# Layer 1's expert tables as steps of the last round

## The chip, the cores and the metric

The kernel runs on one core of one Trainium2 chip. The metric is the device time of one execution in microseconds; the time before is the median of three runs, 2173.02 us (2172.45 to 2176.05). Profiles are of single executions. The core's engines are named PE (TensorE), DVE (VectorE), ACT (ScalarE), POOL (GpSimd) and SP (SyncE, which here only issues transfers).

## What the kernel computes

The input is 4096 tokens of 128 numbers (8 sequences of 512), all in fp32. Two layers run one after the other, and each adds two branches to its input, both fed with the same normalised rows:

```python
xn = _layernorm(x)
x = x + _L0_attn_ref(xn, ...) + _L0_ffn_ref(xn, ...)   # softmax attention; attention with relative positions
                                                       # and 32 experts, 4 for each token
xn = _layernorm(x)
x = x + _L1_attn_ref(xn, ...) + _L1_ffn_ref(xn, ...)   # causal attention with an erf in place of softmax;
return x                                               # a shared expert and 8 experts, 1 for each token
```

Of layer 1, the second branch matters here. Each token goes to the one expert whose router logit is largest:

```python
logits = xf @ router_w
top_idx = jnp.argmax(logits, axis=-1)
top_score = jax.nn.sigmoid(jnp.max(logits, axis=-1))
# for each expert e: w = where(top_idx == e, top_score, 0); xe = xf * w
#                    routed += (silu(xe @ gate[e]) * (xe @ up[e])) @ down[e]
shared = silu(xf @ sh_gate) * (xf @ sh_up) @ sh_down
out = hidden_states + routed + shared
```

## The kernel before

Each engine has its own program, written out by hand, and the programs meet in semaphores. An engine works strictly in the order of its program; a wait holds everything behind it on that engine. The order inside a layer is made by sorting named steps by a written position.

**Layer 1's rounds.** After layer 0's attention and its sorted expert loop, layer 1 runs eight rounds of 512 tokens. `LAYER1` (its names and positions, one list for each engine) is laid out every `PERIOD1 = 27` positions by `layer1_steps`, and each engine goes through its sorted list. A round gathers the rows that layer 0's experts left (POOL), adds and normalises them (DVE), transposes them (PE), runs the causal attention with its erf, and the shared expert. The erf is a chain of ACT functions over 1280 columns (steps `abs`, `ln`, `ext`, `s1`, `s2`, `sq`, `ex2`) and four DVE steps `lap1` to `lap4` behind them. The shared expert is `gate0`, `gate1`, `up0`, `up1` on PE, two products on DVE (steps `up0`, `up1` there too, line 1687) and `down` on PE (line 1223). The attention product is `attv` (line 1229); ACT moves its result out (`o1`), PE transposes it (`fin`, line 1236), DVE adds it to the residual (line 1706).

**Sorting tokens to experts.** In each round PE's `router` and DVE's `top1` choose an expert for each token and add it to running counts, `cums1`. PE's `rank` and DVE's `rank` turn counts into a row number in an expert-sorted buffer in memory, `xs1`: the expert's number times a fixed capacity, plus its rank. ACT scales the rows (`xes`), and POOL writes them there with four indirect transfers (`scatter`, line 698). After the last round `cums1` holds each expert's total.

**The tables.** From the totals, three steps make what the expert loop needs. They alternate between PE and DVE, and both engines have a function `expert_tables(..., n)` for it, with n = 0, 1, 2. Step 0: PE spreads the totals over the accumulator bank `misc`; DVE writes for each expert the first row behind its last token (`tail1_i`, line 1350, counted on semaphore `tail_ready`), then the padded number of rows in tiles of 128 (`width1`). Step 1: PE sums the widths; DVE finds which tiles lie behind which expert (`past1`). Step 2: PE sums those; DVE writes for each of the 40 tiles its expert and its row in `xs1` (`expert1_i`, `place1_i`). DVE counts the end of each step on `table_dve`. Layer 0 has the same three steps, as named steps in its own sorted order; there they share `misc` by turns, and DVE releases it with a copy of one column (line 1535). In layer 1 they stand behind the rounds: PE first waits until `misc` is free for good and until DVE has made the last round's final add (`fin_free`), then does the three steps, each waiting for DVE's answer, with the hand-over on the semaphore `table_pe`.

**The shared accumulator in layer 1.** The steps that write `misc` in the rounds are listed in `MISC1`: `xfT`, `router` and `rank`. Its position in that list is the turn of a step; PE waits on `misc1_free` for the turns before, counts `misc1_full`, and the reader counts `misc1_free`.

**What SP does behind the rounds.** SP's program stands, through the whole of layer 1's rounds, at `zero_tails` (line 503): it waits for `tail_ready`, then writes a tile of zeros behind each of the 8 experts' tokens, waits for all zeros, for all scatters and for the third table, and then loads three groups of four tiles ahead (`load_rows1`, line 561), one group into each of the three buffers of `zin1`.

**The expert loop.** Ten groups of four tiles. PE transposes a group (line 1251), DVE copies it out (line 1721), PE multiplies it by its experts' gate and up weights (line 1262), ACT and DVE make the product, PE transposes that (line 1272) and multiplies by the down weights (line 1283), DVE copies the result out, POOL scatters it back to token order (line 705). At the end SP loads the results and DVE makes the last sums.

Of the kernel before, what the change touches and what calls it, by code (L numbers as in the profile page):

```python
# [18 lines left out]
P = 128  # L19
TT = 4  # L20
# [5 lines left out]
E1 = 8  # L26
# [111 lines left out]
            + tuple(("scatter", at) for at in (26.7, 30.6, 33.1, 37)),  # L138
}


def layer1_steps(engine, rounds):

    got = []
    for r in range(rounds):
        seen = {}
        for what, at in LAYER1[engine]:
            seen[what] = seen.get(what, -1) + 1
            got.append((PERIOD1 * r + at, (what, r, seen[what])))
    return [step for at, step in sorted(got)]  # L150


def order_of(steps, names):

    return {step: i for i, step in enumerate(s for s in steps if s[0] in names)}


def build(nc, io, out):
# [6 lines left out]
    RING2 = order_of(steps, ("prob",))  # L165
    NORM = order_of([s for s in steps if s[2] == 2], ("stats", "ln2_stats"))
    PROJ = order_of(steps, ("proj",))
    MISC1 = order_of(order1["PE"], ("xfT", "router", "rank"))
    SIDE1 = order_of(order1["PE"], ("xn1T", "v1l", "vs"))
    SIDE2 = order_of(order1["PE"], ("xeT", "fin"))  # L170
    xs0 = nc.dram_tensor("xs0", (CAP * E0 + P, P), F32, kind="Internal").ap()
# [4 lines left out]
    with ctx:  # L176
# [127 lines left out]
        def sem(name):  # L304
            return ctx.enter_context(nc.semaphore(name))
# [42 lines left out]
        attention_done = sem("attention_done")  # L348
        experts_loaded = sem("experts_loaded")
        ffn_loaded = sem("ffn_loaded")  # L350
        table_pe = sem("table_pe")
        table_dve = sem("table_dve")
        tail_ready = sem("tail_ready")
        zeroed = sem("zeroed")
# [559 lines left out]
        def _(pe):  # L914
# [229 lines left out]
            for what, r, n in order1["PE"]:  # L1144
                if what == "xn1T":
                    pe.wait_ge(xn1_ready, r + 1)
                    side1_turn(what, r)
                    for t in range(TT):
                        ins = pe.transpose(pair[:, 0, t * P:(t + 1) * P], xn1[:, r % 2, t, :], ident[:, :])
                    ins.then_inc(side1_full, 1)  # L1150
                elif what == "xfT":
                    pe.wait_ge(z1_ready, r + 1)
                    misc1_turn(what, r)
                    for t in range(TT):
                        ins = pe.transpose(misc[:, t * P:(t + 1) * P], z1[:, t, :], ident[:, :])
                    ins.then_inc(misc1_full, 1)
                elif what == "qk":
                    i = gate_turn(r, 0)
                    pe.wait_ge(side1_free, SIDE1["xn1T", r, 0] + 1)
                    gates_turn(i)  # L1160
                    pe.matmul(ring2[:, i % 2, :], w_l1[:, 0, :], xn1T[:, :], start=True, stop=True).then_inc(gates_full, 1)
                elif what == "v1l":
                    side1_turn(what, r)
                    for t in range(TT):
                        ins = pe.matmul(pair[:, 0, t * P:(t + 1) * P], xn1T[:, t * P:(t + 1) * P], w_l1[:, 1, :],
                                        start=True, stop=True)
                    ins.then_inc(side1_full, 1)
                elif what == "router":
                    misc1_turn(what, r)
                    for t in range(TT):  # L1170
                        ins = pe.matmul(misc[:, t * E1:(t + 1) * E1], xfT[:, t * P:(t + 1) * P], w_rt[:, :],
                                        start=True, stop=True)
                    ins.then_inc(misc1_full, 1)
                elif what in ("sim", "simb"):
                    pe.wait_ge(q1_ready, r + 1)
                    for jt in ((0, 1) if what == "sim" else (2, 3)):
                        i = up_turn(r, jt)
                        ups_turn(i)
                        pe.matmul(ring1[:, i % 2, 0:T - jt * P], k1T[:, jt * P:(jt + 1) * P], q1T[:, jt * P:T],
                                  start=True, stop=True).then_inc(ups_full, 1)  # L1180
                elif what in ("gate0", "gate1"):
                    a = int(what == "gate1")
                    i = gate_turn(r, 1 + a)
                    pe.wait_ge(misc1_free, MISC1["xfT", r, 0] + 1)
                    gates_turn(i)
                    pe.matmul(ring2[:, i % 2, :], gate_up[:, E1, a * P:(a + 1) * P], xfT[:, :], start=True, stop=True)\
                        .then_inc(gates_full, 1)
                elif what == "xeT":
                    pe.wait_ge(misc1_free, MISC1["xfT", r, 0] + 1)
                    if r:  # L1190
                        pe.wait_ge(fin_free, r)
                    for t in range(TT):
                        ins = pe.transpose(pair[:, 1, t * P:(t + 1) * P], xfT[:, t * P:(t + 1) * P], ident[:, :])
                    ins.then_inc(side2_full, 1)
                elif what == "rank":
                    pe.wait_ge(cums1_ready, r + 1)
                    misc1_turn(what, r)
                    pe.matmul(misc[:, 0:TT * E1], below[:, :], mask1[:, :, :].rearrange("p t e -> p (t e)"),
                              start=True, stop=False)
                    pe.matmul(misc[:, 0:TT * E1], ones[:, :], cums1[:, 0:TT, :].rearrange("p t e -> p (t e)"),  # L1200
                              start=False, stop=True).then_inc(misc1_full, 1)
                elif what in ("up0", "up1"):
                    a = int(what == "up1")
                    i = up_turn(r, 4 + a)
                    ups_turn(i)
                    pe.matmul(ring1[:, i % 2, :], gate_up[:, E1, (2 + a) * P:(3 + a) * P], xfT[:, :],
                              start=True, stop=True).then_inc(ups_full, 1)
                elif what == "vs":
                    pe.wait_ge(v1_ready, r + 1)
                    side1_turn(what, r)  # L1210
                    for jt in range(TT):
                        ins = pe.matmul(pair[:, 0, jt:TT], v1[:, r % 2, jt, :],
                                        cols[:, C_HALF:C_HALF + 1].to_broadcast([P, TT - jt]), start=jt == 0, stop=jt == TT - 1)
                    ins.then_inc(side1_full, 1)
                elif what == "resid":
                    pe.wait_ge(side1_free, SIDE1["xn1T", r, 0] + 1)
                    if r:
                        pe.wait_ge(o1_ready, r)
                    pe.matmul(acc[:, :], ident[:, :], xn1T[:, :], start=True, stop=False).then_inc(resid_done, 1)
                elif what == "down":  # L1220
                    for a in range(2):
                        pe.wait_ge(ups_free, up_turn(r, 4 + a) + 1)
                        ins = pe.matmul(acc[:, :], down_w[:, E1, a * P:(a + 1) * P], hm[:, a, :], start=False, stop=False)
                    ins.then_inc(hm_used, 1)
                elif what == "attv":
                    pe.wait_ge(v1_ready, r + 1)
                    pe.wait_ge(erf_ready, r + 1)
                    for jt in reversed(range(TT)):
                        ins = pe.matmul(acc[:, jt * P:T], v1[:, r % 2, jt, :], la[:, LAP[jt]:LAP[jt + 1]],
                                        start=False, stop=jt == 0)  # L1230
                    ins.then_inc(down_full, 1)
                elif what == "fin":
                    pe.wait_ge(o1_ready, r + 1)
                    pe.wait_ge(xes_ready, r + 1)
                    for t in range(TT):
                        ins = pe.transpose(pair[:, 1, t * P:(t + 1) * P], o1[:, t * P:(t + 1) * P], ident[:, :])
                    ins.then_inc(side2_full, 1)

            pe.wait_ge(misc1_free, len(MISC1))
            pe.wait_ge(fin_free, rounds)  # L1240
            for n in range(3):
                expert_tables(E1, TILES1, cums1[:, TT, :], width1, past1, n).then_inc(table_pe, 1)
                pe.wait_ge(table_dve, 4 + n)
            of_group1 = {}
            for s in range(SORT1 + 3):
                if s < SORT1:
# [43 lines left out]
        def _(dve):  # L1290
# [310 lines left out]
            for what, r, n in order1["DVE"]:  # L1601
# [55 lines left out]
                elif what == "rank":  # L1657
# [7 lines left out]
                        dve.wait_ge(scattered1, r * TT * 16)  # L1665
                    dve.tensor_scalar(xes[:, :, P:ROW1].bitcast(I32), ids_first[:, :, :], float(T * r), None, ALU.add)
                    dve.tensor_copy(slots1[:, :], slot1f[:, :]).then_inc(rows1_ready, 1)
                elif what in ("sim", "simb"):
                    if r:
                        dve.wait_ge(lz_used, r)  # L1670
# [35 lines left out]
                    dve.tensor_tensor(acc_all[:, r, :, :], acc_all[:, r, :, :], tiles(pair[:, 1, :]), ALU.add)\  # L1706
                        .then_inc(fin_free, 1)

            for n in range(3):
                dve.wait_ge(table_pe, n + 1)  # L1710
                expert_tables(E1, TILES1, 2 * P, tail1_i, count1, ends1, width1, past1, expert1_i, place1_i, n)
            for s in range(SORT1 + 3):
                if s < SORT1:
                    dve.wait_ge(xinT1_full, s + 1)
# [88 lines left out]
```

## Time and profile before

| | |
|---|---|
| median of the runs | 2173.02 us (2172.45 to 2176.05) |
| the profiled execution | 2178.49 us, its span 2176.7 us |
| busy in the span | PE 1895.7 us (87%), DVE 1353.0 (62%), ACT 1127.2 (52%), POOL 939.6 (43%) |
| mean granted clock of PE in the span | 0.947 |

All times of the rows are microseconds from the start of the span of that one execution. A busy share is a mean over stages that have different limits. The chain of waits is the way back from the last instruction: at each point it names what the work there waited for last. A timeline row is one instruction or several of one line, with the idle time of the engine just before it in brackets and what ended it. In a row of windows PEclk is the granted clock: 1.00 is 2.4 GHz and 0.50 is 1.2 GHz.

### The profile page before, as it was taken

Reading aid. Unit: us, or ns where it says so; the run is one execution under the profiler, and the core shown is the slowest. Engines: PE = TensorE matmul, PEld = TensorE weight load, DVE = VectorE, ACT = ScalarE, POOL = GpSimd, SP = SyncE. Lnnn points to the kernel's source line nnn. Section 1 sums busy time; section 2 is a strip of 40 time slices with the busy share of each in tenths; the row PEclk is TensorE's granted clock in tenths of the full one; section 3 lists DMA queues with packets and bytes.
Section 4 is the critical chain, followed back from the end, with each engine's and each line's share of the span. In section 5 each row is a group of like instructions: output and inputs, shape, how many; then the busy total and the mean of one; then the engine's idle time right before and its main releaser. Section 6 shows DMA issues by size and latency. Waiting matters only on the chain.

```text
span 2176.7 us, 29137 instructions
## 1 busy us (share of the span) xinstructions
PE 1895.7 (87%) x9518; PEld 1248.9 (57%) x9518; DVE 1353.0 (62%) x2827; ACT 1127.2 (52%) x1956; POOL 939.6 (43%) x1115
## 2 busy tenths in 40 slices
PE   4999899999989998999899999989996794777584
PEld 2665576556656655665566556656663783444353
DVE  5556756675676567656855675666644345888643
ACT  1454555555555555554555555555555342888721
POOL 4332445254433544352535154433623346777224
PEclk9999999999999999999999999999998796888787
DMA  1000000000000000000000000000022772111033
GB/s 47 1 1 6 1 7 12 8 3 11 8 6 3 11 13 1 6 12 9 1 8 12 7 3 11 8 0 4 10 67 77 212 204 81 48 48 47 16 79 108
DMA packets 89711, 66.11 MB, mean 30 GB/s; under 512 B 11405, under 2 KB 81818, under 8 KB 89562
## 3 DMA queue, kind: packets, MB, share of 16 engines
q1 hardware_dynamic: 71866, 39.11, 6.4%
q0 software_dynamic: 10496, 21.58, 3.3%
q10 hardware_dynamic: 7200, 3.54, 0.6%
q8 instruction: 79, 1.29, 0.3%
q14 instruction: 70, 0.57, 0.1%
HBM read 35.67 MB, written 28.53 MB: 29 GB/s over the span
## 4 chain that ended last, share of the span: by engine, by line
PE 62%; DVE 15%; POOL 9%; issue 6%; SPq 4%; ACT 2%; DMA 2%; POOLq 0%; DVEq 0%; ACTq 0%
PE ring L1011 10%; PE acc L1051 10%; PE ring L1034 8%; PE ring L1038 5%; PE ring L1039 5%; PE ring L1040 5%; POOL yg L691 5%; DVE negmax L1478 4%; PE ring L1014 3%; DVE rot_a L1469 2%; DVE rot_b L1470 2%; PE misc L949 2%; SPq L518 2%; POOL xs L698 1%; PE misc L956 1%
## 5 line engine op out<-in xcount | busy, mean ns | idle before, releaser
L1478 DVE TENSOR_REDUCE negmax<-ring 128x1 f32<-128x512 f32 x1024 | 693.6, 687 | 444.9 <-PE ring L1011 250.1
L752 ACT ACTIVATE probs<-ring 128x512 f32<-128x512 f32 x1024 | 604.0, 597 | 609.9 <-PE ring L1040 408.7
L1011 PE MATMUL ring<-kmask,qrep 96*128 96x512 f32 x1024 | 456.0, 445 | 74.0 <-DVE negmax L1478 72.3
L1034 PE MATMUL ring<-qrep,kmask 128*128 128x512 f32 x1024 | 417.5, 408 | 10.5 <-ACT probs L752 8.8
L1011 PEld LDWEIGHTS ring<-kmask,qrep 96*128 96x128 f32 x1024 | 194.0, 189 | 284.8 <-DVE negmax L1478 156.0
L594 POOL TENSOR_TENSOR pool_spare<-neghalf 128x1 f32<-128x1 f32 x64 | 12.4, 194 | 585.4 <-ACT krep L745 583.1
L640 POOL TENSOR_TENSOR rot_a<-rot_a,rot_b 128x512 f32<-128x512 f32 x128 | 163.7, 1279 | 211.5 <-DVE rot_b L1470 211.0
L1051 PE MATMUL acc<-probs,vext 128*9 128x512 f32 x2048 | 250.6, 608 | 0.0
L1034 PEld LDWEIGHTS ring<-qrep,kmask 128*128 128x128 f32 x1024 | 195.6, 191 | 66.7 <-ACT qrep L761 14.8
L645 POOL TENSOR_TENSOR u_lo<-rot_a,u_hi 128x512 fp32r<-128x512 f32 x128 | 165.7, 1294 | 99.0 <-ACT u_hi L757 99.0
L1014 PE MATMUL ring<-pos_hi,u_hi 128*128 128x512 f32 x512 | 203.9, 398 | 0.0
L1038 PE MATMUL ring<-u_hi,pos_hi 128*128 128x512 f32 x512 | 203.0, 396 | 0.0
L1039 PE MATMUL ring<-u_hi,pos_lo 128*128 128x512 f32 x512 | 202.5, 396 | 0.0
L1040 PE MATMUL ring<-u_lo,pos_hi 128*128 128x512 f32 x512 | 201.4, 393 | 0.0
L634 POOL TENSOR_SCALAR kmask<-krep,headmask 128x512 fp32r<-128x512 f32 x256 | 173.2, 693 | 0.0
L691 POOL DMA_INDIRECT yg<-ys,slots x128 | 134.6, 1052 | 46.7 <-issue 38.4
L663 POOL DMA_INDIRECT xs<-xk,slots x128 | 128.1, 1000 | 48.7 <-issue 29.4
L757 ACT ACTIVATE u_hi<-rot_a 128x512 fp32r<-128x512 f32 x128 | 80.6, 629 | 103.7 <-POOL rot_a L640 103.7
L1051 PEld LDWEIGHTS acc<-probs,vext 128*9 128x9 f32 x2048 | 43.9, 90 | 130.4 <-issue 113.1
L1040 PEld LDWEIGHTS ring<-u_lo,pos_hi 128*128 128x128 f32 x512 | 96.2, 188 | 23.8
L1039 PEld LDWEIGHTS ring<-u_hi,pos_lo 128*128 128x128 f32 x512 | 96.1, 188 | 22.5
L1038 PEld LDWEIGHTS ring<-u_hi,pos_hi 128*128 128x128 f32 x512 | 97.0, 190 | 20.6
(307 smaller groups left out, 2763.8 us busy)
## 6 DMA issues: line engine op xcount, KB each, us to landing
ys<-y_tm SPq DMA_DIRECT2D x40, 256.0 KB, 2.6
zin<-xs SPq DMA_DIRECT2D x120, 64.0 KB, 2.1
zin<-xs SPq DMA_DIRECT2D x40, 66.0 KB, 1.9
zin<-xs ACTq DMA_DIRECT2D x40, 64.0 KB, 2.4
xs<-zeros SPq DMA_DIRECT2D x33, 64.0 KB, 1.6
x_in<-in_x SPq DMA_DIRECT2D x8, 256.0 KB, 2.8
xs<-xk,slots POOLq DMA_INDIRECT x128, 2.3
yg<-ys,slots POOLq DMA_INDIRECT x128, 2.6
```

Of the source, the lines that this page charges most:

```text
L634: ins = pool.tensor_scalar(kmask[:, HG * (g % 3) + h, :], krep[:, :], headmask[:, h:h + 1], 1.0, ALU.mult, ALU.mult)
L645: pool.tensor_tensor(u_lo[:, u_of(g), n, :], rot_a[:, k % 2, :], u_hi[:, u_of(g), n, :].bitcast(F32), ALU.subtract).then_inc(ulo_ready, 1)
L691: pool.indirect_dma_start(yg[:, b, k, t, :], None, ys0, bass.IndirectOffsetOnAxis(slots0[:, r, c:c + 1], 0),).then_inc(gathered[b][k // 3] ...
L752: act.activation(probs[:, i % NPROB, :], ring2[:, i % 2, :], ACT.Exp, scale=float(HD) ** -0.5).then_inc(ring2_free, 1)
L1011: ins = pe.matmul(ring1[:, r % 2, :], qrep[0:96, g % 3, t * P:(t + 1) * P], kmask[0:96, HG * (g % 3) + h, :], start=True, stop=not rel(g))
L1014: ins = pe.matmul(ring1[:, r % 2, :], u_hi[:, u_of(g), h, t * P:(t + 1) * P], pos_hi[:, :], start=False, stop=True)
L1034: ins = pe.matmul(ring2[:, r % 2, :], kmask[:, HG * (g % 3) + h, at_keys], qrep[:, g % 3, :], start=True, stop=not rel(g))
L1038: pe.matmul(ring2[:, r % 2, :], pos_hi[:, at_keys], u_hi[:, u, h, :], start=False, stop=False)
L1039: pe.matmul(ring2[:, r % 2, :], pos_lo[:, at_keys], u_hi[:, u, h, :], start=False, stop=False)
L1040: ins = pe.matmul(ring2[:, r % 2, :], pos_hi[:, at_keys], u_lo[:, u, h, :], start=False, stop=True)
L1051: ins = pe.matmul(acc[32 * h:32 * h + HD + 1, :], vext[:, KIND[g], n, HG * HEADS_OF[g] + h, :], probs[:, (g * 16 + HG * n + h) % NPROB, :] ...
L1478: dve.tensor_reduce(negmax[:, g % 2, t, h:h + 1], ring1[:, r % 2, :], AX.X, ALU.max, negate=True).then_inc(ring1_free, 1)
```

## The change

The three table steps of layer 1 become steps of the last round in PE's and DVE's sorted orders, at positions 28.6, 29.6 and 31 on PE (behind `up1`, ahead of `down`) and 28.8, 29.8 and 31.2 on DVE (behind `rank`, ahead of the products `up0` and `up1`). They take turns in `misc` like the other steps of `MISC1`: PE waits for `table_dve` and for its turn, counts `misc1_full`, and DVE, when it has written its part, releases the bank with a copy of one column, as in layer 0. The steps behind the rounds and the semaphore `table_pe` are gone. SP's program is the same: its waits for `tail_ready` and for `table_dve` are met when the moved steps count them.

```diff
+TABLES1 = {"PE": (28.6, 29.6, 31), "DVE": (28.8, 29.8, 31.2)}
...
         for what, at in LAYER1[engine]:
             seen[what] = seen.get(what, -1) + 1
             got.append((PERIOD1 * r + at, (what, r, seen[what])))
+        if r == rounds - 1:
+            for n, at in enumerate(TABLES1.get(engine, ())):
+                got.append((PERIOD1 * r + at, ("table", r, n)))
     return [step for at, step in sorted(got)]
...
-    MISC1 = order_of(order1["PE"], ("xfT", "router", "rank"))
+    MISC1 = order_of(order1["PE"], ("xfT", "router", "rank", "table"))
...
-        table_pe = sem("table_pe")
...
+                elif what == "table":
+                    pe.wait_ge(table_dve, 3 + n)
+                    pe.wait_ge(misc1_free, MISC1[what, r, n])
+                    expert_tables(E1, TILES1, cums1[:, TT, :], width1, past1, n).then_inc(misc1_full, 1)
...
             pe.wait_ge(misc1_free, len(MISC1))
             pe.wait_ge(fin_free, rounds)
-            for n in range(3):
-                expert_tables(E1, TILES1, cums1[:, TT, :], width1, past1, n).then_inc(table_pe, 1)
-                pe.wait_ge(table_dve, 4 + n)
...
+                elif what == "table":
+                    dve.wait_ge(misc1_full, MISC1[what, r, n] + 1)
+                    expert_tables(E1, TILES1, 2 * P, tail1_i, count1, ends1, width1, past1, expert1_i, place1_i, n)
+                    dve.wait_ge(table_dve, 4 + n)
+                    dve.tensor_copy(spare[:, :], neghalf[:, 0:1]).then_inc(misc1_free, 1)
...
-            for n in range(3):
-                dve.wait_ge(table_pe, n + 1)
-                expert_tables(E1, TILES1, 2 * P, tail1_i, count1, ends1, width1, past1, expert1_i, place1_i, n)
```

## Rows read from the trace of the kernel before

**Rows 1.** The page: busy us, share of the span and instructions of each engine.

```profile
PE 1895.7 (87%) x9518; PEld 1248.9 (57%) x9518; DVE 1353.0 (62%) x2827; ACT 1127.2 (52%) x1956; POOL 939.6 (43%) x1115
```

**Rows 2.** Chain of waits, 2040 to 2082: start us, duration us, what.

```profile
2058.74 4.62 PE acc L1229 x8
...
2065.27 0.70 DVE acc_all L1706
...
2066.10 0.20 PE misc L929 x2
...
2066.42 0.17 DVE tail_i L1350
...
2067.10 0.38 SPq L503
...
2071.51 1.82 DMA xs<-zeros
...
2073.82 0.36 SPq L561
...
2077.81 1.81 DMA zin<-xs
2079.67 1.12 PE ring L1251 x4
2080.78 1.71 PE ring L1262 x2
```

**Rows 3.** Timeline behind the last round: start us, us, engine, line, out<-in, count.

```profile
2070.24 0.17 DVE L1367 TENSOR_SCALAR place_i<-past 1x40 int32<-1x40 f32 x1
...
2077.41 1.09 PE L1251 MATMUL ring<-ident,zin 128*128 128x128 f32 x4 [7.54 <-DMA zin<-xs]
...
2078.82 0.68 DVE L1721 COPY xinT<-ring 128x512 f32<-128x512 f32 x1
```

**Rows 4.** Windows: us, busy us (instructions) by engine, PEclk, DMA share, GB/s.

```profile
core 0: us, PE busy (x) PEld busy (x) DVE busy (x) ACT busy (x) POOL busy (x), PEclk, DMA share, GB/s
2045.00:2050.00 5.00, 2.59 (x6) 0.68 (x4) 0.69 (x1) 4.93 (x5) 2.87 (x3) 1.00 0.16 54
2050.10:2063.00 12.90, 4.26 (x8) 2.28 (x8) 5.97 (x4) 5.38 (x5) 0.00 (x0) 0.50 0.00 0
2063.80:2067.00 3.20, 0.93 (x8) 0.59 (x8) 1.20 (x5) 2.01 (x4) 0.00 (x0) 1.00 0.00 0
2067.20:2084.00 16.80, 7.28 (x21) 4.50 (x22) 2.91 (x13) 0.00 (x0) 0.00 (x0) 0.50 0.36 90
2084.30:2090.00 5.70, 5.70 (x19) 2.73 (x18) 2.90 (x6) 1.83 (x4) 0.00 (x0) 1.00 0.30 70
2090.00:2140.00 50.00, 50.00 (x270) 34.31 (x269) 26.46 (x52) 13.44 (x25) 24.92 (x27) 1.00 0.22 60
```

**Rows 5.** Timeline of the last round, 2045 to 2056.

```profile
2045.52 2.07 PE L1223 MATMUL acc<-hm,down_w 128*128 128x512 f32 x4
...
2045.72 0.69 DVE L1687 TENSOR_TENSOR hm<-sg,ring 128x512 f32<-128x512 f32 x1 [1.03 <-PE ring L1206]
...
2047.75 0.96 POOL L698 DMA_INDIRECT xs<-xes,slots  x1 [0.30 <-issue]
...
2051.77 1.49 DVE L1692 SCALAR_TENSOR_TENSOR la<-ls,lt 128x1280 f32<-128x1280 f32 x1 [5.35 <-ACT ls L872]
...
2053.36 1.49 DVE L1696 SCALAR_TENSOR_TENSOR la<-ls,la 128x1280 f32<-128x1280 f32 x1
...
2055.57 1.49 DVE L1700 TENSOR_TENSOR la<-la,lp 128x1280 f32<-128x1280 f32 x1 [0.72 <-ACT lp L883]
```

**Rows 6.** DMA issues from 2040 to 2090: count, median us to landing.

```profile
xs<-xes,slots POOLq DMA_INDIRECT x4, 2.3
```

**Rows 7.** Timeline of layer 0's table steps.

```profile
1658.34 0.18 DVE L1350 TENSOR_TENSOR tail_i<-misc,room 1x32 int32<-1x32 f32 x1 [0.54 <-PE misc L930]
...
1659.44 0.15 DVE L1535 COPY spare<-neghalf 128x1 f32<-128x1 f32 x1
...
1664.04 0.15 DVE L1535 COPY spare<-neghalf 128x1 f32<-128x1 f32 x1
```

## The prediction

> **What bounds the kernel now.** I read the page first. TensorE is busy 87% of the span [rows 1], but that average joins three parts with different limits, and the change touches only the joint between the eight rounds of layer 1 and the sorted expert loop behind them. So the chain of waits comes next, cut to that joint [rows 2]. Read it downwards. The last round's attention product runs on PE from 2058.74, its result is added to the residual on DVE from 2065.27 (0.70, so to 2065.97), and only then the chain passes through the tables: PE counts at 2066.10, DVE writes the tail rows at 2066.42, SP issues zeros from 2067.10, the last of them goes out at 2071.51 and takes 1.82 to land, SP issues the first load at 2073.82, and PE works again at 2077.41 [rows 3]. From the end of the round to the first transposes nothing but tables, zeros and loads is on the chain. After it, the windows show PE busy 50.00 of 50.00 us in the expert loop [rows 4], so that loop starts when its first rows are there and takes as long as PE needs; it holds no fixed time of day that would swallow an earlier start. Last, the timeline of the round itself [rows 5] shows what each engine has free where the new steps are put.
>
> **What goes away.** The three table steps of layer 1 leave the stretch behind the round. PE's wait for the final add stays, and the first thing behind it is now the transposes of the first row group. In the profiled run the first table matmul after that wait starts at 2066.10 and the first transpose at 2077.41 [rows 2, 3]: 11.31 us between them, if the loads have landed by then.
>
> Have they? PE meets table step 0 where it now starts the shared expert's down product, 2045.52 [rows 5]. DVE's tail row comes 2066.42 - 2066.10 = 0.32 later, 2045.84. The first load is issued 2073.82 - 2066.42 = 7.40 after the tail row, with the zeros' landing in between: 2053.24. The eighth load goes out at 2077.81 and lands 1.81 later, 13.2 after the tail row: 2059.0. Eight issues span 3.99 us (0.57 each), so the third group's four land near 2061.3. The other two conditions of SP are met sooner: the last scatter starts at 2047.75, takes 0.96 and 2.3 from issue to landing [rows 5, 6], 2051.0 at most, and the third table ends near 2050.4 (next part). PE wants the rows at 2066.1, so the first two groups have 7 us in hand and the third nearly 5 and its own later turn. SP has nothing else to issue there, so no queue is held up by the early zeros and loads; POOL's scatters, four at a time when nothing else moves data (DMA share 0.16 [rows 4]), share the transfer engines with them and have the same slack.
>
> A small second term: the second group's transposes at 2079.67 waited for their load (2077.81 + 1.81 = 2079.62), though the copy that they need otherwise ended at 2078.82 + 0.68 = 2079.50 [rows 2, 3]. With the rows already there, 0.1 us less.
>
> **What is added in the round.** Three PE steps (twelve small matmuls), three DVE steps, and behind each DVE step a copy of one column that releases the accumulator. The chain as it ran behind the round took from 2066.10 to 2070.24 + 0.17 = 2070.41, 4.31 us. The copy is known from layer 0, 0.15 [rows 7]; I take 0.2 with its start, three times 0.6. So 4.9 us, from 2045.52 to 2050.4. PE ran most of that chain at half clock [rows 4], so it is no low estimate.
>
> Behind the steps on DVE, in its order, stand the two products of the shared expert (up0 and up1, 0.69 each) and the first erf step lap1. Before, the products ended at 2045.72 + 0.69 = 2046.4 and DVE then sat idle 5.35 us until ScalarE's square came; lap1 ran at 2051.77 [rows 5]. That idle time is the cover. Now: 2050.4 + 2 x 0.72 = 2051.85, and lap1 starts at about 2051.95, 0.2 late. Who waits for that: lap2 follows 1.59 behind lap1, and after lap2 DVE sat idle 0.72 again until ScalarE's exponential [rows 5]. So a delay of lap1 up to about 0.6 is absorbed, the next step starts at 2055.57 as before, and the round's end does not move. The cost is nothing; without that cover it is one us for each us over. The bounds: layer 0's three steps, between much other work, took from 1658.34 to 1664.04 + 0.15 = 5.85 [rows 7], counted from DVE's first instruction; with 0.32 ahead of it that is 6.2, ends at 2051.7 and brings lap1 1.5 late, +0.9. Below nothing there is no gain, as ScalarE's chain is untouched and sets 2055.57. I take 0, as these steps meet an emptier stretch.
>
> PE's own queue: down now stands behind the table steps and waits for up0 and up1, 2051.2 and 2051.9. It took 2.07 at full clock; at half clock 4.2, so it ends by 2055.5 at worst, before the attention product at 2058.74. No one else waits for it. PE waits inside the tables, but nothing behind them there but down. One semaphore goes and SP's waits are the same; nothing to price.
>
> **The clock.** PE works at half clock from 2067.2 to 2084.0 (granted 0.50, 1.2 GHz) and at 1.00 (2.4 GHz) after 2084.3 [rows 4]. So the tail's first 6.8 us from 2077.41 run at half. In them PE has two sets of transposes (1.09 and 1.12 [rows 2, 3]) and the gate and up products from 2080.78 [rows 2], together some 5.6 us of work at half clock. If all of that ran at full clock it would save 2.8; the row for 2063.8 to 2067.0, granted 1.00 after the attention product, makes that thinkable. The other way: the attention product started at 2058.74 at 0.50 and full clock came between 2063.0 and 2063.8, 4.3 to 5.1 later, whereas in the tail it came 3.3 to 3.5 after 2080.78, so 1.8 us more at half, +0.9, can be bad luck. I take 0: the new tail follows a pause in which PE is busy 0.93 of 3.20 us, much like the old one.
> The Trainium skill (TensorE: Matmul & The Clock Gate, "Part 1: The HAM clock gate") says that the array is throttled by default and that activity releases it. By that rule a tail close behind the attention product could start released; by it the sum would be 2158.8 instead of 2161.6. The trace agrees as far as 0.50 with PE busy 4.26 of 12.90 us and 1.00 with 5.70 of 5.70 go.
>
> **The sum.** -11.31 - 0.1 + 0 + 0 = -11.4 us. The profiled execution took 2178.49 (span 2176.7), which is 5.5 above the median of the runs, 2173.02; no term depends on that surplus, so I take the difference from the median: 2161.6.
>
> **The rivals.**
> 1. The tables overrun their cover. For it: DVE is in order and the margin is only 0.5 us. Against: the pieces are measured at half clock. Layer 0's pace gives +0.9, 2162.5, and twice that overrun 2163.5. Chance 0.08.
> 2. The tail starts at full clock: -2.8 more, 2158.8. For it the granted 1.00 at 2063.8; against it the pause with little work behind that. Chance 0.05.
> 3. It does less than it says: only the tables leave the path and zeros and loads still run behind the round, because SP reaches them late. Then 4.3 are saved, 2168.7, just at the edge of no change. Against it: SP's issue at 2067.10 stands 0.68 behind the tail row, so SP was waiting for it and for nothing else. Chance 0.03.
> 4. The other side, slower. DVE stands still in the new steps, each waiting for PE, while ScalarE's results are ready. lap1 can be late by 0.6 for nothing and by 12.0 for a draw; beyond that the kernel is slower. The tables would have to end near 2062.3, 16.8 us after their start instead of 4.9, each hand-over 4 us longer. If they took 21, lap1 would come 16.2 late, 15.6 past cover, 2173.02 - 11.4 + 15.6 = 2177.2. For it: PE's step sits behind up1 and resid, and DVE's queue behind PE's step. Against: both stand ahead of down in PE's order, which started at 2045.52, and wait for nothing of DVE's later work. Chance 0.04.
>
> **How the numbers follow.** Forecast 2161.6 with 0.80. Its own range takes -0.9 to +0.9 for the clock, +0.9 for the cover, and the spread of the runs before (2172.45 to 2176.05): 2160 to 2164. Reaching to rivals 1 and 2: 2159.0 to 2165.0. Two parts in a thousand, 4.3 us, is about what can be told from no change. Faster holds the forecast, rivals 1 and 2 and a third of rival 3, 0.80 + 0.08 + 0.05 + 0.01 = 0.94; the rest of rival 3 is no change, 0.02; rival 4 is slower, 0.04.
>
> **What would show it.** In the chain of waits of the changed kernel the final add of the last round is followed directly by PE's transposes, with no zeros and no load between. SP's eight zeros stand near 2046.5 and the first load near 2053, both counted with the round where it was. On DVE the table steps end by 2050.5, lap1 starts within 0.6 of its old distance from ScalarE's square, and the third erf step still waits for ScalarE. The forecast is wrong if the third erf step comes late behind lap2, if PE's first transposes wait for a load, or if the granted clock in the tail's first 7 us is not near 0.50.

## The result and the profile after

The changed kernel takes 2164.09 us in the median (2162.34 to 2166.25), the kernel before 2173.02: ratio 0.9952, 95% interval 0.9938 to 0.9966, that is 7 to 13 us less. The forecast was 2161.6. The profiled execution of the changed kernel took 2163.03 us, its span 2161.2.

The profiled spans differ by 15.5 us, more than the medians (8.9), so the first thing to find is which part of this belongs to the change. The change begins in the last round, behind ACT's last scaled row (step `xes`). That row starts at 2042.8 in the profile before and at 2039.5 in the one after: 3.3 us of the difference lie ahead of any changed instruction. From there to the end of the span it is 133.9 us before and 121.7 after, 12.2 less. This stretch is what the profiles below are compared by.

The chain of waits of the changed kernel behind the erf (start us, duration us, what), where [rows 2] stood:

```profile
2053.84 1.50 DVE la L1713
...
2055.48 4.10 PE acc L1237 x8
2059.60 1.15 ACT o L897 x4
...
2060.79 0.66 PE pair L1244 x4
2061.45 0.83 issue
2062.28 0.95 PE ring L1256 x4
...
2064.36 1.09 PE ring L1256 x4
2065.45 3.41 PE ring L1267 x4
```

The final transposes are followed by 0.83 us (in the timeline below, DVE's final add) and then by PE's transposes of the first row group. No zeros and no load are left on the chain. Before, 12.14 us lay between the final add's start and those transposes (2065.27 to 2077.41 [rows 2, 3]).

The timeline of the changed kernel in the last round, to be read against [rows 5]:

```profile
2042.37 0.23 PE L933 MATMUL misc<-cums,ones 128*32 128x8 f32 x2
...
2042.70 0.15 DVE L1355 TENSOR_TENSOR tail_i<-misc,room 1x8 int32<-1x8 f32 x1 [3.16 <-PE misc L934]
...
2043.39 4.81 SPq L507 DMA_DIRECT2D xs<-zeros  x8
...
2047.01 0.15 DVE L1677 COPY spare<-neghalf 128x1 f32<-128x1 f32 x1
...
2047.12 1.29 DVE L1697 TENSOR_TENSOR hm<-sg,ring 128x512 f32<-128x512 f32 x2
2047.86 3.78 PE L1231 MATMUL acc<-hm,down_w 128*128 128x512 f32 x4 [1.43 <-DVE hm L1697]
...
2048.50 1.49 DVE L1702 SCALAR_TENSOR_TENSOR la<-ls,lt 128x1280 f32<-128x1280 f32 x1
...
2049.99 30.00 SPq L565 DMA_DIRECT2D zin<-xs  x28
...
2052.31 1.49 DVE L1710 TENSOR_TENSOR la<-la,lp 128x1280 f32<-128x1280 f32 x1 [0.72 <-ACT lp L887]
...
2061.49 0.69 DVE L1716 TENSOR_TENSOR acc_all<-acc_all,pair 128x512 f32<-128x512 f32 x1 [6.15 <-PE pair L1244]
2062.28 0.94 PE L1256 MATMUL ring<-ident,zin 128*128 128x128 f32 x4 [0.83 <-issue]
```

The tables run from 2042.37 to 2047.16. DVE's idle time ahead of the first erf step, 5.35 us before, is gone: tables and the two products fill it. But the third erf step (2052.31) still waits 0.72 us for ACT, the same 0.72 as in [rows 5], so the round is not longer. The first load goes out at 2049.99, 12.3 us before PE wants it (that row counts 28 loads over 30 us; those behind the first twelve belong to groups behind the three loaded ahead).

Windows of the changed kernel (columns as in [rows 4]):

```profile
2047.80:2055.40 7.60, 3.78 (x4) 1.17 (x4) 6.58 (x6) 4.45 (x4) 0.00 (x0) 0.71 0.38 94
2055.40:2060.00 4.60, 4.08 (x8) 2.15 (x8) 0.00 (x0) 0.40 (x2) 0.00 (x0) 0.63 0.24 59
2062.20:2066.00 3.80, 2.58 (x9) 1.81 (x10) 1.41 (x6) 0.00 (x0) 0.00 (x0) 0.53 0.07 12
2066.00:2070.00 4.00, 4.00 (x7) 1.71 (x6) 0.92 (x2) 0.60 (x1) 0.00 (x0) 0.59 0.33 82
2070.00:2075.00 5.00, 5.00 (x19) 2.51 (x19) 2.43 (x6) 1.44 (x3) 0.00 (x0) 1.00 0.22 48
```

PE still begins the expert loop near half clock, 0.53 and 0.59 for its first 7.8 us, as it did before.

### The profile page after: what moved, and what is told of

Same layout as the page of the kernel before. It is cut to its first block, busy times and chain, and to the rows that moved or that the text cites. A ratio compares the mean times of both kernels' runs of the same rounds, so it can differ in the third digit from the quotient of the medians.

```text
span 2161.2 us, 29142 instructions
## 1 busy us (share of the span) xinstructions
PE 1891.8 (88%) x9518; PEld 1247.9 (58%) x9518; DVE 1354.2 (63%) x2830; ACT 1126.9 (52%) x1956; POOL 937.2 (43%) x1115
## 4 chain that ended last, share of the span: by engine, by line
PE 60%; DVE 15%; POOL 11%; issue 7%; SPq 3%; ACT 2%; DMA 2%; POOLq 0%; DVEq 0%; ACTq 0%
PE ring L1015 10%; PE acc L1055 10%; PE ring L1038 8%; POOL yg L695 6%; PE ring L1042 5%; PE ring L1043 5%; PE ring L1044 5%; DVE negmax L1483 5%; PE ring L1018 3%; DVE rot_a L1474 2%; DVE rot_b L1475 2%; PE misc L953 2%; SPq L522 2%; POOL xs L702 1%; PE misc L960 1%
## 5 line engine op out<-in xcount | busy, mean ns | idle before, releaser
L1038 PE MATMUL ring<-qrep,kmask 128*128 128x512 f32 x1024 | 416.5, 407 | 10.6 <-ACT probs L756 8.8
L598 POOL TENSOR_TENSOR pool_spare<-neghalf 128x1 f32<-128x1 f32 x64 | 12.3, 192 | 585.0 <-ACT krep L749 582.9
```

The source lines that it names most:

```text
L1038: ins = pe.matmul(ring2[:, r % 2, :], kmask[:, HG * (g % 3) + h, at_keys], qrep[:, g % 3, :], start=True, stop=not rel(g))
```

## The experiments

Theory: the gain is the stretch of zeros and first loads, 11 us, that hung on the first table step; the tables themselves are hidden in DVE's idle time, and hidden only there. Rivals: the tables' own time is a part of the gain; the place in the round does not matter; a part of the gain is paid back elsewhere.

Single executions of one kernel spread by several us, so for each run the profiled stretch stands beside the timed ratio:

| kernel | last xes starts | span | from one to the other | timed ratio to before |
|---|---|---|---|---|
| before | 2042.8 | 2176.7 | 133.9 | |
| before again (e9) | 2040.8 | 2173.7 | 132.9 | 0.9991 (0.9978 to 1.0005) |
| changed | 2039.5 | 2161.2 | 121.7 | 0.9952 (0.9938 to 0.9966) |
| changed again (e5) | 2036.1 | 2157.6 | 121.5 | 0.9960 (0.9946 to 0.9973) |
| changed, third (e10) | 2047.1 | 2167.9 | 120.8 | 0.9942 (0.9926 to 0.9958) |
| e1, zeros held | 2042.2 | 2176.1 | 133.9 | 0.9997 (0.9987 to 1.0007) |
| e2, only the first table | 2039.5 | 2168.0 | 128.5 | 0.9994 (0.9982 to 1.0006) |
| e6, the same again | 2037.4 | 2166.1 | 128.7 | 0.9975 (0.9965 to 0.9985) |
| e3, tables ahead of lap3 | 2046.7 | 2174.0 | 127.3 | 0.9966 (0.9950 to 0.9981) |
| e4, extra matmuls | 2043.3 | 2160.0 | 116.7 | 0.9911 (0.9891 to 0.9931) |
| e7, early row groups | 2048.0 | 2163.4 | 115.4 | 0.9916 (0.9900 to 0.9932) |
| e8, both | 2040.7 | 2154.8 | 114.1 | 0.9922 (0.9906 to 0.9938) |

**e1: the tables in the round, the zeros held back.** SP works in order, so this wait holds the zeros and, behind them, the loads.

```diff
+            sp.wait_ge(fin_free, rounds)
             zero_tails(E1, tail1_i, xs1, ROW1, 2 + E0 + E1, 2)
```

> The tables are steps of the last round as in the changed kernel, but SP waits for the last final add before it sends the zeros, so zeros and first loads stand behind the round again. Theory (the gain is the zeros' and loads' stretch behind the round, which hung on the first table step alone): zeros 0.4 us behind the final add, the last issued 4.4 later and landed 1.8 later, first load 0.5 later, four loads landed 3.6 later: PE's first transposes some 10.7 us behind the add, the gain over the kernel before shrinks to 0.7 us (about 2172.3). Rival (rival 3 of the prediction: taking the tables off the path is worth 4.3 us by itself): 2168.7.

Measured: 0.9997, which is the theory's 0.7 us but with an interval (0.9987 to 1.0007) that can't tell it from nothing, and the stretch 133.9, to the tenth that of the first profile before. The chain of waits of e1:

```profile
2065.12 0.70 DVE acc_all L1717
...
2066.34 0.37 SPq L507
...
2070.71 1.60 DMA xs<-zeros
...
2072.80 0.36 SPq L565
...
2076.79 3.23 DMA zin<-xs
2080.06 1.12 PE ring L1257 x4
```

Behind the final add come the zeros and the loads, as in [rows 2], only without tables among them. PE's timeline in e1:

```profile
2076.50 1.09 PE L1257 MATMUL ring<-ident,zin 128*128 128x128 f32 x4 [11.42 <-DMA zin<-xs]
```

The first transposes come 11.38 us behind the final add's start, against 12.14 before: 0.8 less, near the theory's 0.7. It is lost again at the second group, whose last load took 3.23 us to land against 1.81 in [rows 2] (why stays open); its transposes come 14.94 behind the add, against 14.40 before. So taking the tables off the path by itself leaves nothing in the stretch, and rival 3's 4.3 us is refuted: steps 1 and 2 had always run beside the zeros. The gain comes from sending the zeros, and the loads behind them, early.

**e2 and e6: only step 0 in the round.**

```diff
-TABLES1 = {"PE": (28.6, 29.6, 31), "DVE": (28.8, 29.8, 31.2)}
+TABLES1 = {"PE": (28.6, 60, 61), "DVE": (28.8, 60, 61)}
```

> Only table step 0 is in the round, steps 1 and 2 stand behind the final transposes. Theory: zeros go out early and land early, but the first load waits for the third table: steps 1 and 2 end about 2.3 us behind the final add, the four loads land 4.0 later, so PE's first transposes come 6.2 us later than in the changed kernel, and of the gain about 5 us remain (2168). Rival (the zeros are the whole of it and steps 1 and 2 cost nothing): as the changed kernel, 2162 to 2164. Other rival (the loads hang on the tables alone, zeros early are worth nothing): as before, 2173.

The chain of waits of e2:

```profile
2061.28 0.69 DVE acc_all L1716
...
2062.62 0.61 PE misc L940 x2
...
2064.03 0.18 DVE place_i L1372
...
2064.77 0.36 SPq L565
...
2068.76 2.99 DMA zin<-xs
2071.80 1.12 PE ring L1256 x4
```

The zeros are gone from the chain, and steps 1 and 2 are now on it with the loads behind them: the stretch is 128.5, 7.2 longer than the mean of the changed kernel's three (121.3) and 4.9 shorter than the mean of before's two (133.4). That is the theory's 5 us. But the timed ratio said 0.9994, no gain. The two disagree, so the kernel was timed again:

> Only table step 0 in the round, once more: its own stretch of the trace was 5.8 us shorter than before, its timed ratio 0.9994. Theory (the stretch is what counts; the timing was drawn down by chance in the earlier stages): ratio near 0.9975, 0.9965 to 0.9985. Rival (steps 1 and 2 behind the round cost more in undisturbed executions than in the profiled one): 0.999 to 1.000 again.

0.9975, as the theory has it, with the stretch 128.7 again. (The 5.8 us of this expectation are 5.4 by the table, 133.9 less 128.5.) The first timing of e2 is unexplained beyond the spread ahead of the round that the table shows; the two intervals meet only at their edges.

**e3: the tables in the round, but where DVE has no time for them.**

```diff
-TABLES1 = {"PE": (28.6, 29.6, 31), "DVE": (28.8, 29.8, 31.2)}
+TABLES1 = {"PE": (36, 36.1, 36.2), "DVE": (36.4, 36.5, 36.6)}
```

> All three steps are in the round, but on DVE between the second and the third erf step, where DVE has only 0.72 us to spare (on PE behind down). Theory (no cover there, one us for each us): three steps with their hand-overs take 4.7, the third erf step comes 4.0 us late, PE's first transposes too, and of the gain 7.4 us remain (about 2166). Rival (the position in the round does not matter as long as SP can start early): 2162 to 2164, the third erf step within 0.3 us of its place.

The timeline of e3 on DVE:

```profile
2057.28 1.49 DVE L1706 SCALAR_TENSOR_TENSOR la<-ls,la 128x1280 f32<-128x1280 f32 x1
2058.68 0.15 DVE L1355 TENSOR_TENSOR tail_i<-misc,room 1x8 int32<-1x8 f32 x1
...
2063.03 0.17 DVE L1372 TENSOR_SCALAR place_i<-past 1x40 int32<-1x40 f32 x1
...
2063.31 1.49 DVE L1710 TENSOR_TENSOR la<-la,lp 128x1280 f32<-128x1280 f32 x1
```

The third erf step no longer waits for ACT but for the tables. It starts 16.6 us behind the last xes, against 12.8 in the changed kernel: 3.8 late, where 4.0 was expected. The ratio 0.9966 is 7.4 us, as expected, within an interval of 4 to 11; the stretch is 6.0 longer than the changed kernel's mean, of which 3.8 is this delay and the attention product's 4.61 us at half clock (4.08 in the changed kernel's first profile) a part of the rest. The place matters: the tables took 4.70 us here and the cover was 0.72, so about one us was paid for each us over the cover.

**e4: PE kept busy.**

```diff
+                for n, at in enumerate((36, 36.1, 41.5, 46)):
+                    got.append((PERIOD1 * r + at, ("warm", r, n)))
...
+                elif what == "warm":
+                    pe.wait_ge(misc1_free, len(MISC1))
+                    width_w = (512, 512, 256, 256)[n]
+                    pe.matmul(misc[:, 0:width_w], ident[:, :], xn1T[:, 0:width_w], start=True, stop=True)
```

> The changed kernel with four more matmuls on PE in its last round, whose results nobody reads: two of 512 columns between down and the attention product, one of 256 behind the attention product and one of 256 behind the final transposes. Theory (in the changed kernel the attention product and the tail's first 7 us run at half clock because PE idled before): the granted clock stays at 1.00, the attention product takes 2.4 in place of 4.1 to 4.6 us and the tail's first two groups 2.0 to 2.8 us less, so 3.5 to 5 us less than the changed kernel (about 2159). Rival (the clock falls all the same, or the extra matmuls hold up the attention product): no change to 1 us more, 2163 to 2165.

The timeline of e4 on PE:

```profile
2051.22 3.78 PE L1238 MATMUL acc<-hm,down_w 128*128 128x512 f32 x4 [1.42 <-DVE hm L1704]
...
2054.80 3.00 PE L1216 MATMUL misc<-xn1T,ident 128*128 128x512 f32 x4
...
2059.28 2.40 PE L1244 MATMUL acc<-la,v 128*128 128x128 f32 x8 [1.48 <-DVE la L1720]
...
2066.67 1.98 PE L1274 MATMUL ring<-gate_up,xinT 128*128 x4
```

The attention product takes 2.40 in place of 4.08 and the first gate and up products 1.98 in place of 3.62 (a timeline row's duration). The windows show what the engine did:

```profile
2051.00:2056.00 5.00, 4.78 (x6) 2.18 (x7) 3.75 (x4) 4.97 (x4) 0.00 (x0) 0.50 0.31 81
2056.00:2060.00 4.00, 2.52 (x7) 1.05 (x6) 2.98 (x2) 0.08 (x1) 0.00 (x0) 0.87 0.49 111
2060.00:2064.00 4.00, 3.19 (x13) 1.64 (x11) 0.41 (x1) 2.27 (x5) 0.00 (x0) 1.00 0.21 54
```

With down and the first two extra matmuls in a row, PE is busy 4.78 of 5.00 us at 0.50, and then the granted clock rises and stays at 1.00. The Trainium skill (TensorE: Matmul & The Clock Gate, "Part 1: The HAM clock gate") has activity as what releases the throttle; the trace agrees. The stretch is 116.7, 4.6 shorter than the changed kernel's mean, inside the expected 3.5 to 5, and the ratio is 0.9911.

**e7 and e8: the first two row groups in the round, without and with extra matmuls.** With the rows there early, nothing but program order keeps PE from transposing them in the round. `rows_turned(n)` holds the loop's transposes of group n, `rows_copied(n)` DVE's copies of it.

```diff
+EARLY1 = {"PE": (40.5, 41.5), "DVE": (39.5, 46)}
...
+                elif what == "rows":
+                    if n == 0:
+                        pe.wait_ge(ups_free, up_turn(r, 5) + 1)
+                    rows_turned(n)
...
+                elif what == "rows":
+                    rows_copied(n)
...
-            pe.wait_ge(fin_free, rounds)
...
+                        if g == 0 and j == 2:
+                            pe.wait_ge(fin_free, rounds)
```

e8 has this and two `warm` matmuls of 512 columns at 36 and 36.1.

> The changed kernel, with the loop's first two row groups (PE's transposes, DVE's copies) moved into the last round too: the first ahead of the attention product, the second behind it, and the wait for the final add put off until the gate and up products need that bank. Theory (since zeros and loads are early, PE's next 4 us behind the round are bound only by the order of its program): gate and up products start 4.0 us earlier than in the changed kernel, about 2160 by the median of the first timing, ratio 0.993. Rival (the first group's loads come too late for the slot ahead of the attention product, or DVE's copies hold up the last add): no gain, 0.995 or above.

> As e7_early_rows, with two matmuls of 512 columns behind down whose results nobody reads. Theory (the gain of the earlier groups and that of the clock add up: attention product 2.4 us, first gate and up products 3.5 in place of 5.4): 3.5 us less than e7_early_rows, ratio 0.9905 to 0.9915, the fastest of all. Rival (with the row groups ahead of it PE is busy enough by itself, the two matmuls add nothing): as e7_early_rows within 1 us.

The timeline of e7 on PE, then that of e8:

```profile
2061.94 1.08 PE L1156 MATMUL ring<-ident,zin 128*128 128x128 f32 x4 [1.96 <-DMA zin<-xs]
...
2063.93 4.21 PE L1252 MATMUL acc<-la,v 128*128 128x128 f32 x8 [0.90 <-DVE la L1737]
...
2067.98 0.60 PE L1156 MATMUL ring<-ident,zin 128*128 128x128 f32 x4
...
2069.38 0.66 PE L1259 MATMUL pair<-ident,o 128*128 128x128 f32 x4 [0.80 <-ACT o L900]
2069.88 1.98 PE L1278 MATMUL ring<-gate_up,xinT 128*128 x4
```

```profile
2056.60 2.40 PE L1257 MATMUL acc<-la,v 128*128 128x128 f32 x8 [1.32 <-DVE la L1742]
...
2060.74 1.98 PE L1283 MATMUL ring<-gate_up,xinT 128*128 x4
```

In e7 the first group's transposes did wait for their load, 1.96 us, but they ended at 2063.02, ahead of the attention product's start, so nothing was lost. The gate and up products start 21.9 us behind the last xes, against 25.7 in the changed kernel's first profile: 3.8 earlier, 4.0 were expected. The stretch fell by 5.9, more than that, and these products run at full clock (1.98) without any extra matmul. PE idles only 0.80 us between the attention product's end and them, where the changed kernel had 2.72 us with 0.66 of work ahead of its first transposes. That this shorter pause kept the clock up is argued from these rows, not tested apart. As the products were at full clock already, e8 adds little: its attention product is 1.8 us shorter (2.40 against 4.21), its products are no shorter, and the stretch is 1.3 shorter than e7's, not 3.5, which is nearer to the rival's 1 us. The timed ratios, 0.9916 and 0.9922, can't tell the two apart. Both beat the changed kernel: e8 has the shortest stretch, 19.3 us below before's mean, e7 the lower ratio.

**e9 and e10: both kernels again, without an edit.** The timed gain of the change, 8.9 us in medians, was less than the stretch showed.

> The changed kernel once more, beside the kernel before and the three others of this job, since single executions of one kernel spread over several us. Theory (11.4 us of serial work leave the path, less what layers of chance in the earlier stages add): ratio 0.9948 with its interval over 0.9935 to 0.996. Rival (the first timing of 8.9 us in the medians was the true size and a part of the 11.4 is paid elsewhere in the round): 0.9959 and above.

> The kernel before, timed against itself, with a second profile of it. Theory (single executions differ by some us in the stages ahead of the last round, and only there): ratio 1.000 with an interval of about 0.0013 to each side, and from the last round's scaled rows (xes) to the end again 133 to 135 us. Rival (the first profile of the kernel before was an unlucky one in the last stretch too, by some 3 us): 130 to 131 us.

> The changed kernel a third time. Theory: from xes to the end 121 to 123 us, as in its two profiles (121.7, 121.5), and a ratio that lies with the first two (0.9952, 0.9960) around 0.9946, the 11.4 to 12 us of the stretch. Rival (a part of the stretch's gain is lost ahead of it in undisturbed executions): 0.996 or above, while the stretch is the same.

The stretch repeats within 1.0 us: 133.9 and 132.9 before, 121.7, 121.5 and 120.8 after, means 133.4 and 121.3, 12.1 apart. Before's second, 132.9, is a tenth under what was expected and 1.9 above the rival's 130 to 131; the changed kernel's third, 120.8, is 0.2 under its 121 to 123. The ratios of the change, 0.9952, 0.9960 and 0.9942, average 0.9951, 10.6 us; the first two lie below the 11.4, the third above. e5's 0.9960 by itself fell on its rival's side (0.9959 and above), e10's 0.9942 on the theory's. e9 against itself gave 0.9991 with 1 inside. No loss ahead of the round is shown, and one of an us or two can't be excluded by these timings.

## Where the prediction was right and where wrong, step by step

- **The 11.31 us.** From the final add to the first transposes it is 12.14 before and 0.79 after (2061.49 to 2062.28), 11.35 less; the other profiles give 12.10 (e9) and 0.79 twice (e5, e10). The working held to a tenth.
- **The zeros and loads in time.** From the tail row to the first load 7.40 were reckoned, 7.29 measured (2042.70 to 2049.99). PE waited for no load.
- **The tables' time.** 4.9 reckoned, 4.79 measured; the first erf step started 9.0 us behind the last xes both times (2051.77 and 2048.50), not 0.2 late, and the third kept its 0.72 us of idle time. Layer 0's pace, the upper bound, did not occur. e3 shows that the cover was needed and what it is worth.
- **Down at half clock.** Reckoned 4.2 at worst, measured 3.78.
- **The second row group.** It follows the first by 2.08 in place of 2.26 us; 0.1 was reckoned.
- **The clock, taken as 0.** The tail's first 7.8 us had 0.53 and 0.59, so the 0 came true, but in part by luck. The reason given, a pause much like the old one, misreads the rows: the old tail came after 7.54 us of idle PE [rows 3], the new one 2.72 us behind the attention product, with 0.66 of work between. In that pause the granted clock stood at 1.00 and fell just as the tail began, as these two windows of the changed kernel show (columns as in [rows 4]):

```profile
2059.50:2062.00 2.50, 0.72 (x5) 0.42 (x4) 0.51 (x1) 2.38 (x5) 0.00 (x0) 1.00 0.00 0
2062.50:2069.00 6.50, 5.36 (x13) 2.91 (x12) 1.85 (x6) 0.10 (x1) 0.00 (x0) 0.50 0.19 44
```

  In e10 it was the same (1.00 from 2066.5 to 2069.5, 0.50 from 2069.64 to 2076.0); in e5 it stayed at 0.50 from 2051.6 to 2065.0. So rival 2 was nearer than the rows had made it look. The 1.8 us put down to bad luck were counted from 2080.78, but PE had worked without a gap since 2079.67 [rows 2], so at most 0.8 of them is in the rows. The attention product took 4.08 in place of 4.61, half a us by chance of when the clock rose: it took 4.61 again in e5 and 3.91 in e10. Rival 2 did not come by itself; e4 shows what full clock is worth when it is made to come. Rival 2's price of 2.8 is about what e4 gives for the tail, near 3 of the 4.6; the other 1.7 lie in the attention product, which the prediction did not count.
- **Rival 3's price was wrong.** It put the tables' own 4.31 us on the path. In [rows 2] the zeros hang on the tail row of step 0 alone and land at 2073.33, while the last table ends at 2070.41 [rows 3]: steps 1 and 2 lay beside the zeros. e1 leaves nothing of it in the stretch, and so a case with a chance of 0.03 belonged wholly with no change.
- **The end time.** 2161.6 against 2164.09. The sum of -11.4 is a ratio of 0.9948 and lies inside all three intervals of the change, so the 2.5 us that are missing in the first medians are within what the timing resolves. That the difference could be taken from the median was right for the most part: e9's span is 3.0 us shorter than the first profile's, and 2.0 of these lie ahead of the last xes, 1.0 behind it.

## What to carry to other kernels

When a step off to the side starts a long chain of transfers, look for the first of its results that a transfer needs, and move that. The rest may have been hidden beside those transfers, as steps 1 and 2 were here, and comes onto the chain when only the first is moved: e2 kept 4.9 of the 12.1 us. So move it too. Put it where the engine that carries it idles for another engine, and count the idle time of every later step that still waits, since that is the cover. Where runs spread by more than the effect, compare profiles from the last instruction ahead of the change to the end.

## What the runs showed beside this

The same instructions ahead of the change end at quite different times: the last xes starts between 2036.1 and 2048.0 in the twelve profiles, and the stretch behind it repeats within 1 us for the three kernels profiled more than once. And 3.0 us of matmuls that nobody needs, ahead of the attention product (with two short ones behind it), made the changed kernel's stretch 4.6 us shorter: without them PE ran that product and most of the tail's first 7 us at half clock (e4).
